# A two-layer hybrid model on one core: preparation of the later attentions moved into layer norms, and edge sums with a chain one round late

**Profiler page.** How to read it: one execution, slowest core, us unless ns; L and a number is a source line. 1 busy time by engine, 2 the same in 40 slices (tenths; PEclk the granted TensorE clock), 3 DMA queues, 4 the chain that set the end, 5 groups by cost and what they waited for, 6 DMA issues and landing times. The chain is left out here.

```text
span 2908.1 us, 49908 instructions
## 1 busy us (share of the span) xinstructions
PE 2029.8 (70%) x17461; PEld 1395.8 (48%) x17461; DVE 1775.8 (61%) x3469; ACT 1350.9 (46%) x2103; POOL 796.3 (27%) x510
## 2 busy tenths in 40 slices
PE   0476659956755656992677677777657798989868
PEld 0244349943533445991344444444434455555545
DVE  2566633344278443336799999999944666666643
ACT  1111115432100223541799999999932244444441
POOL 0100037140000007343477766777500200000000
PEclk7688759986877557995899999998868799999989
DMA  7000013220011002321000000000010000000001
GB/s 208 1 0 0 0 33 111 64 66 29 0 61 55 0 1 86 91 76 50 14 8 8 10 8 9 8 8 10 2 20 0 10 9 9 9 9 9 9 10 29
DMA packets 146295, 82.97 MB, mean 29 GB/s; under 512 B 80025, under 2 KB 136226, under 8 KB 145698
## 3 DMA queue, kind: packets, MB, share of 16 engines
q1 hardware_dynamic: 137890, 63.40, 8.4%
q0 software_dynamic: 8192, 16.79, 2.0%
HBM read 46.97 MB, written 29.29 MB: 26 GB/s over the span
## 5 line engine op out<-in xcount | busy, mean ns | idle before, releaser
L1788 POOL TENSOR_TENSOR hyp_log_u<-hyp_log_u,hyp_log_e 128x1024 f32<-128x1024 f32 x144 | 340.4, 2364 | 221.8 <-ACT hyp_log_u L1730 218.4
L511 POOL DMA_INDIRECT sent<-all_xn,moe_place x128 | 126.0, 984 | 815.1 <-DVE moe_place L674 776.7
L2715 DVE TENSOR_REDUCE dot_least<-dot_q_ps 128x1 f32<-128x128 f32 (+3 forms) x512 | 243.1, 489 | 150.2 <-PE dot_q_ps L2535 144.1
L621 ACT ACTIVATE moe_h<-moe_h_ps,all_b 128x128 f32<-128x128 f32 x680 | 194.2, 368 | 211.8 <-PE moe_h_ps L565 211.7
L1877 DVE COPY_PREDICATED hyp_dist<-hyp_near,hyp_log_u 128x1024 f32<-128x1024 uint16 x144 | 268.2, 1862 | 0.0
L2670 ACT ACTIVATE dot_weights<-dot_k_ps 128x1024 f32<-128x1024 f32 x160 | 163.8, 1024 | 124.6 <-PE dot_k_ps L2565 121.9
L1590 PE MATMUL hyp_e_ps<-hyp_nq_marked,hyp_nk 128*128 128x64 bf16 (+3 forms) x768 | 154.5, 264 | 74.6 <-ACT hyp_log_e L1724 27.9
L1600 PE MATMUL hyp_n_ps<-hyp_nq_plain,hyp_nk 128*128 128x64 bf16 (+3 forms) x768 | 115.9, 261 | 128.3 <-DVE hyp_dist L1872 128.3
L1846 DVE TENSOR_SCALAR_CACHE_REDUCE hyp_near<-hyp_e_ps 128x1024 bf16<-128x1024 f32 x144 | 175.9, 1222 | 32.6 <-PE hyp_e_ps L1591 23.9
L565 PE MATMUL moe_h_ps<-moe_xt,moe_up_weights 128*128 128x128 f32 x1360 | 185.4, 281 | 7.1 <-DVE moe_xt L700 6.5
L1872 DVE SCALAR_TENSOR_TENSOR hyp_dist<-hyp_n_ps,hyp_half_curve,hyp_log_e 128x1024 f32<-128x1024 f32 x144 | 184.3, 1280 | 1.7 <-ACT hyp_log_u L1730 1.7
(11 more groups left out here) (474 smaller groups left out, 4910.1 us busy)
## 6 DMA issues: line engine op xcount, KB each, us to landing
moe_xs<-sent SPq DMA_DIRECT2D x38, 256.0 KB, 3.2
returned<-moe_ys SPq DMA_DIRECT2D x38, 256.0 KB, 2.4
nys_edge_cols<-in_L_attn_b_adj_cols SPq DMA_DIRECT2D x16, 512.0 KB, 3.6
dot_ks<-dot_kraw SPq DMA_DIRECT2D x128, 32.0 KB, 1.9
sent<-in_x SPq DMA_DIRECT2D x4, 736.0 KB
sent<-in_x SPq DMA_DIRECT2D x2, 1248.0 KB
all_W<-in_L_ffn_W SPq DMA_DIRECT2D x1, 2048.0 KB
sent<-all_xn,moe_place POOLq DMA_INDIRECT x128, 2.2
```

Source lines behind the costliest of these rows:

```text
L621: ins = nc.scalar.activation(h[:, n % 3, j, :], h_ps[:, n % 2, j, :], ACT.Relu, bias=W["b1"][:, bass.ds(e * HC + j, 1)])
L1788: nc.gpsimd.tensor_tensor(a, a, log_e2[:, t % 2], ALU.add).then_inc(sum_done, 1)
L2715: nc.vector.tensor_reduce(least[:, G % 2, i, j:j + 1], o[:, 0:(i + 1) * P], AX.X, ALU.max, negate=True).then_inc(max_done, 1)
```

**Timings so far.**

| what | us |
|---|---|
| median of 3 runs (2901.2 to 2907.19) | 2902.27 |
| the profiled execution, its time / its span | 2910.25 / 2908.1 |
| busy: TensorE, VectorE, ScalarE, GpSimd | 2029.8, 1775.8, 1350.9, 796.3 |
| edge sums: block opens / ScalarE's last copy | 810.6 / 958.4 |
| layer norm ahead of the hyperbolic stage: table load starts / square root starts / stage opens | 1346.2 / 1355.4 / 1366.3 |
| hyperbolic stage: first matmul / first score | 1374.7 / 1395.3 |
| layer norm ahead of the dot stage: table load starts / square root starts / stage opens | 2229.7 / 2239.5 / 2250.3 |
| dot stage: first matmul / first score | 2261.6 / 2270.7 |
| one ScalarE pass of 128x1024, float32 | 1.0 to 1.1 |
| one VectorE reduction of 128x512 / 128x128 from PSUM | 0.69 / 0.28 |

**Task.**

```python
# landmark attention: 16384 edges, 1024 nodes, 32 channels
data = (enc @ wq) @ (enc @ wk).T / sqrt(32)
A_raw = segment_sum(adj_vals * data[adj_rows, adj_cols], adj_rows, n)
...
# hyperbolic attention, 16 heads of 8
q, k, v = xn @ Wq.T, xn @ Wk.T, xn @ Wv.T
diff_sq = max(|q|^2 - 2 q.k + |k|^2, 0)
...
# dot attention, 16 heads of 8
q, k, v = split(xn @ w_qkv, 3)
out = softmax(causal(q @ k.T / sqrt(8))) @ v @ w_out + b_out
```

**Change tried.** Loads: the four-fold copies of Wq and Wk of both attentions are no longer loaded; the plain weights are, and VectorE makes the copies at the start of the stage. The loads of the hyperbolic stage go from the first layer norm to the one ahead of their stage, those of the dot stage one layer norm later. The tiles that must be zero are allocated ahead of that layer norm, and ScalarE fills them there. The edge sums are unrolled; ScalarE converts the columns; VectorE's chain of a round is put between the marks of the next.

```diff
-def layernorm(nc, stage, X, XT, K, loads=(), kept=None):
+def layernorm(nc, stage, X, XT, K, loads=(), kept=None, zeros=()):
...
             nc.scalar.preload_act_table(ACT.Sqrt)
+            for a in zeros:
+                nc.scalar.activation(a, K["zero"].to_broadcast(list(a.shape)), ACT.Copy)
             for k in range(2):
                 act.sem_inc(copied[k], 1)
...
 # edge sums, TensorE
+                for r in range(ROUNDS):
+                    take(r)
+                    if r:
+                        add_up(r - 1)
+                add_up(ROUNDS - 1)
 # edge sums, ScalarE
+                for r in range(ROUNDS):
+                    act.wait_ge(cols_loaded[r % 2], 16 * (r // 2 + 1))
+                    if r >= 2:
+                        act.wait_ge(at_col_ready, r - 1)
+                    nc.scalar.activation(cols[:, r % 2], edge_cols[:, r % 2, :], ACT.Copy).then_inc(cols_ready, 1)
 # edge sums, VectorE
-                        nc.vector.tensor_scalar(cols[:], edge_cols[:, k, :], float(T - 1), None, ALU.min).then_inc(cols_ready, 1)
...
+                def mark_cols(r, c):
+                    ins = nc.vector.tensor_scalar(at_col[:, r % 2, c, :], cols[:, r % 2], float(T - 1), K["index"][:, c:c + 1], ALU.min, ALU.is_equal)
...
+                for r in range(ROUNDS + 1):
+                    new, old = r < ROUNDS, r > 0
+                    if new:
+                        dve.wait_ge(cols_ready, r + 1)
+                        if r >= 2:
+                            dve.wait_ge(take_ready, r - 1)
+                        mark_cols(r, 0)
+                    if old:
+                        dve.wait_ge(take_ready, r)
+                        nc.vector.tensor_reduce(taken[:], take_ps[:].rearrange("p a b n -> p (a b) n")[:, :, 0:3 * QK_DIM].rearrange("p e (s d) -> p e d s", s=3), AX.X, ALU.add).then_inc(taken_read, 1)
+                        o = parts[:, (r - 1) % 2]
+                    if new:
+                        mark_cols(r, 1)
+                        mark_cols(r, 2)
+                    if old:
+                        dve.wait_ge(taken_read, r)
...
+                        nc.vector.tensor_tensor(taken[:], taken[:], val, ALU.mult).then_inc(step, 1)
...
+                    if new:
+                        mark_cols(r, 3)
+                        if r >= 2:
+                            dve.wait_ge(summed, r - 1)
+                    if old:
+                        dve.wait_ge(step, n.before + n.n)
+                        nc.vector.tensor_copy(o[:, :, 0, :], taken[:]).then_inc(step, 1)
+                        n.n += 1
+                    if new:
+                        mark_rows(r, 0, 2)
...
 # load_hyperbolic
-            parts += [(W[n][:, g, j], a[:, j:j + 1, :].to_broadcast([C, 4, DH])) for j in range(PER)]
     parts += [(W[tile][:], D[f"L1_attn_a_{n}T"]) for n, tile in (("Wq", "plain_q"), ("Wk", "plain_k"), ("Wv", "Wv"), ("Wo", "Wo"))]
+    zeros = [W["ks"][:].rearrange("p a b c d -> p (a b c d)").bitcast(F32), W["nk"][:].rearrange("p a b c -> p (a b c)").bitcast(F32)]
+    zeros += [W[n][:].rearrange("p a b c d -> p (a b c d)") for n in ("v9", "v9_pair")]
 # hyperbolic_fast
-            nc.gpsimd.memset(ks[:], 0.0).then_inc(emptied, 1)
-            for tile in (v9, v9_pair):
-                nc.gpsimd.memset(tile[:], 0.0).then_inc(cleared, 1)
-            nc.vector.tensor_scalar(Wq[:], Wq[:], -2.0, None, ALU.mult).then_inc(scaled, 1)
+            nc.vector.tensor_scalar(copies_of(Wq), head(plain_q), -2.0, None, ALU.mult)
+            nc.vector.tensor_copy(copies_of(Wk), head(plain_k)).then_inc(scaled, 1)
-            nc.vector.memset(nk[:], 0.0).then_inc(emptied, 1)
 # dot
-            nc.gpsimd.memset(ks[:], 0.0).then_inc(emptied, 1)
-            nc.gpsimd.memset(v32[:], 0.0).then_inc(cleared, 1)
-            pool.wait_ge(cleared, 1)
             nc.gpsimd.memset(v32[:, :, :, :, DH:DH + 1], 1.0).then_inc(cleared, 1)
             pool.wait_ge(loaded, W["loads"])
             nc.gpsimd.tensor_tensor(X[:], X[:], bo[:, None, :].to_broadcast([P, TILES, C]), ALU.add).then_inc(biased, 1)
...
 # dot, VectorE
+            dve.wait_ge(loaded, W["loads"])
+            for i, w in enumerate((Wq, Wk)):
+                ins = nc.vector.tensor_copy(w[:].rearrange("c g j r n -> c (g j) r n"), W["qkv"][:, i * C:(i + 1) * C].rearrange("c (a n) -> c a n", n=DH)[:, :, None, :].to_broadcast([C, HEADS, 4, DH]))
+            ins.then_inc(replicated, 1)
             nc.vector.memset(shift[:], 0.0)
             nc.vector.tensor_copy(ident[:], K["ident"])
 # program
-                    loads = [(expert_weights["loaded"], expert_loads), (hyperbolic_weights["loaded"], hyperbolic_loads)]
+                    loads = [(expert_weights["loaded"], expert_loads)]
+                if i == HYPERBOLIC:
+                    loads = [(hyperbolic_weights["loaded"], hyperbolic_loads)]
```

More of the change, by code:

```diff
@@ L20 @@
 LAST_MIXTURE = 3
-BEFORE_DOT = 5
+HYPERBOLIC, DOT = 4, 6
 HEADS = 16
@@ L76, in constants @@
     at["rooms"] = np.broadcast_to(np.arange(40)[None, :], (P, 40))
+    at["zero"] = np.zeros((P, 1))
     at["ones"] = np.ones((P, P))
@@ L1158, in landmark_attention @@
             count = s.sb("count", [P, T], F16)
-            cols = s.sb("cols", [P, ROUND * P], F16)
+            cols = s.sb("cols", [P, 2, ROUND * P], F16)
             at_col = s.sb("at_col", [P, 2, QT, ROUND * P], BF16)
@@ L1163, in landmark_attention @@
             parts = s.sb("parts", [P, 2, ROUND, 3, QK_DIM], BF16)
-            nothing, blank = s.sb("nothing", [P, 3 * QK_DIM], BF16), s.sb("blank", [P, T], BF16)
             turn_ps, take_ps, sum_ps = s.ps("turn_ps", [P, 2, P]), s.ps("take_ps", [P, 2, ROUND // 2, P]), s.ps("sum_ps", [P, T])
-            rows_ready, turned, prepared, cols_ready, at_col_ready, at_row_ready, take_ready, taken_read, parts_ready, summed, step, total = (
-                s.sem(n) for n in ("rows_ready", "turned", "prepared", "cols_ready", "at_col_ready", "at_row_ready", "take_ready", "taken_read", "parts_ready", "summed", "step", "total"))
+            rows_ready, turned, cols_ready, at_col_ready, at_row_ready, take_ready, taken_read, parts_ready, summed, step, total = (
+                s.sem(n) for n in ("rows_ready", "turned", "cols_ready", "at_col_ready", "at_row_ready", "take_ready", "taken_read", "parts_ready", "summed", "step", "total"))
             cols_loaded = [s.sem(f"cols_loaded{k}") for k in range(2)]
@@ L1173, in _ @@
             def _(sp):
[L1174 to L1178, removed]
+                for r in range(ROUNDS):
+                    if r >= 2:
+                        sp.wait_ge(cols_ready, r - 1)
+                    a = D["L0_attn_b_adj_cols"][r * ROUND * P:(r + 1) * ROUND * P]
+                    sp.dma_start(edge_cols[:, r % 2, :], a[None, :].to_broadcast([P, ROUND * P])).then_inc(cols_loaded[r % 2], 16)
             @block.tensor
@@ L1184, in _ @@
                 nc.tensor.transpose(turn_ps[:, 1, :], edge_vals[:], K["ident"]).then_inc(turned, 1)
[L1185 to L1202, removed]
@@ L1203, in _, with take @@
-                nc.tensor.matmul(sum_ps[0:3 * QK_DIM, :], nothing[:], blank[:], start=False, stop=True).then_inc(total, 1)
+                def take(r):
+                    pe.wait_ge(at_col_ready, r + 1)
+                    if r:
+                        pe.wait_ge(taken_read, r)
+                    for e in range(ROUND):
+                        for c in range(QT):
+                            ins = nc.tensor.matmul(take_ps[:, e // 4, e % 4, 0:3 * QK_DIM], at_col[:, r % 2, c, e * P:(e + 1) * P],
+                                                   keys[:, c].rearrange("p s d -> p (s d)"), start=(c == 0), stop=(c == QT - 1))
+                    ins.then_inc(take_ready, 1)
@@ new lines, in add_up @@
+                def add_up(r):
+                    pe.wait_ge(at_row_ready, r + 1)
+                    pe.wait_ge(parts_ready, r + 1)
+                    for e in range(ROUND):
+                        ins = nc.tensor.matmul(sum_ps[0:3 * QK_DIM, :], parts[:, r % 2, e].rearrange("p s d -> p (s d)"), at_row[:, r % 2, e, :],
+                                               start=(r == 0 and e == 0), stop=(r == ROUNDS - 1 and e == ROUND - 1))
+                    ins.then_inc(summed, 1)
+                for r in range(ROUNDS):
+                    take(r)
+                    if r:
+                        add_up(r - 1)
@@ L1205, in _ @@
+                add_up(ROUNDS - 1)
             @block.scalar
             def _(act):
-                act.wait_ge(total, 1)
+                for r in range(ROUNDS):
+                    act.wait_ge(cols_loaded[r % 2], 16 * (r // 2 + 1))
+                    if r >= 2:
+                        act.wait_ge(at_col_ready, r - 1)
+                    nc.scalar.activation(cols[:, r % 2], edge_cols[:, r % 2, :], ACT.Copy).then_inc(cols_ready, 1)
+                act.wait_ge(summed, ROUNDS)
```

(137 more changed lines are left out.)

**Outcome.** New time over old: 0.9707, so faster.

The changed kernel takes 2819.04 us (median of 4 runs, 2816.79 to 2820.14), against 2904.53 us before: a ratio of 0.9707, 95% interval 0.9692 to 0.9721, so 85.5 us less. The profiled execution took 2819.17 us, its span is 2817.3 us.

The account below looks back on a forecast made before the run. The kernel was taken as a row of stages, each worth its own last wait, with VectorE the limit in the edge sums. Gains of 32 + 38 + 5 + 1 = 76 us gave 2826 us, range 2812 to 2842.

Parts of the forecast that it names:

- The first layer norm: First layer norm: ScalarE idles 32.4 us while SyncE issues broadcast loads; taking them out gains about 32 us.
- The row on which the forecast rested: End of the first layer norm: ScalarE idle from 38.8 to 71.2 us while SyncE issues broadcast loads of hyperbolic weights.
- The edge sums: Edge sums: VectorE limits the 8.5 us round; 2.2 us less in 16 rounds, 35 us, plus 3 at the start.
- a filling of VectorE's waits: Edge sums: marks fill the waits of VectorE's chain, within a round counted at 6.1 us, with some waits 6.3.
- The start of the edge sums: Start of the edge sums: the loads wait no longer, 3 us gained.
- The hyperbolic stage: Hyperbolic stage and layer norm ahead: about 6.5 us and 1 gained, 1.5 to 2.5 lost to ScalarE's fills: net 5.
- The gain to the first score: Start of hyperbolic stage: without GpSimd's fill, VectorE's 6.96 us cast loses about 6.5 us, the copies behind 1.
- ScalarE's fills: Layer norm ahead of the hyperbolic stage: fills take some 9 us and hold its square root up by 1.5 to 2.5.
- The dot stage: Start of dot stage: GpSimd's 9.07 us bias sum holds the casts up as the fills did: 0 to 1 us gained.
- The way to a slower end: Edge sums: two-operation compare loses its rate (up to 43 us more), unrolled code starves TensorE for as much: 2912 us.

**Why the prediction was right, and where its steps were off.**

The main cause of the 85.5 us is two things. The first layer norm was held open by SyncE issuing 38 transfers of weights that were not needed until much later: 32.2 us. The edge sums became 41.2 us shorter, because VectorE has less to do in a round, TensorE's gather no longer stands behind its own sums, and VectorE's chain, one round late, no longer waits for the gather.

**The first layer norm: 32 us forecast, 32.2 measured.** With the 38 transfers issued there again, into tiles that nothing reads, the stage took 52.7 us and the kernel 2853.0; with the six plain loads there, 22.4 and 2819.3. So it was the 32 broadcast transfers that the change does without, and the new place of the six adds 2.3 us at most. The row on which the forecast rested was SyncE's: an unbroken run of issues while every other engine was idle. The Trainium skill, page "Perfetto Trace Analysis", section "What DMA-bound means", names an issuing engine whose track is solid with transfers as a bound by descriptor generation. The trace agrees with its kind, but besides issues of 0.42 to 0.58 us it shows a single one of 9.8 us among the broadcast transfers of the kernel before (9.9 with the 38 put back). Why SyncE stood still there stays open.

**The edge sums: 38 us forecast, 41.2 measured, by a count that was right only with the new order.** The forecast counted VectorE's passes (6.1 us a round, 6.3 with waits; measured 5.97) and said that TensorE ends inside the round. That was read from a round of 8.5 us, in which VectorE waited 0.25 us for the gather (8.0 us over all 16 rounds). The mean round before was 8.67 us long, as the 16 conversions start between 816.9 and 946.9 us, so a round gained 2.7 us and not the 2.2 that were forecast; that 38 came close to 41.2 is in part luck, as this made up for a gain at the start that did not come. With VectorE's work cut but the chain left in its own round, the kernel took 2854.8 us: TensorE did not end inside a shorter round, and VectorE waited 20.0 us for it. The waits came where sums took 3.6 us instead of 1.9, at the lower of TensorE's clocks, with the next gather queued behind them. With the gather put ahead of the sums alone the kernel took 2832.0 us. By the length of the stage, and added in this order, fewer passes with the unrolled code brought 11.0 us, TensorE's order 16.8, and the chain one round late 13.5. The forecast had the order down only as a filling of VectorE's waits.

**The start of the edge sums: 3 us forecast, nothing came.** The first column marks start 7.1 us after the block opens, before and after. The loads are issued 2 us earlier, but the first lands 5.9 us after its issue and not 4.3, and ScalarE's conversion then takes 1.06 us where VectorE's took 0.69. Why the load lands later stays open.

**The softmax behind the edge sums, not forecast: 1.7 us.** Its two groups of matmuls took 2.08 and 1.71 us before and 1.12 and 0.95 after. The granted clock in this stage was 0.50 before and 0.96 after, and with the old edge sums put back the stage was 5.98 us long again. It is not a sure gain: with the six loads put into the first layer norm, and the same edge sums as in the change, the clock was 0.67 and the stage took 5.06.

**The hyperbolic stage: 5 us net forecast, 7.4 measured.** The gain to the first score was mis-sized, 8.6 us and not 7.5, and ScalarE's fills held the layer norm up by 1.2 us and not 1.5 to 2.5. The mechanism held, as far as the trace shows: with GpSimd's fill gone, a cast that had taken 6.96 us beside it took 0.37, and the first matmul came 6.7 us earlier. About 1 us more was overlooked: VectorE's own fill of 3.47 us had put off the keys, so that SyncE was still issuing their transfers when the rows on which the first score waits were ready (1388.51 us, issued from 1389.56). In the changed kernel those go out at once (1304.29 and 1304.32). No run put the fills back alone.

**The dot stage: 0 to 1 us forecast, 0.3 measured.** The step of the forecast held: the fills are gone there as well, but GpSimd's sum over 128x4096 moved up into their place, and VectorE's copy of 128x512 that came behind it took 9.02 us. With that sum held back until VectorE's small tiles were made, the copy took 0.41 us, the first matmul came 8.6 us earlier, and the kernel took 2813.0. The Trainium skill, page "SBUF — State Buffer", section "Who interferes with whom", states that VectorE's copies, in their mode of two ports, and GpSimd share a port pair that the first to issue holds for its whole instruction. By that rule the copy ends with the sum, and the trace agrees: 0.3 us after it.

**The way to a slower end did not happen.** The forecast feared that the compare with two operations loses its rate and that the unrolled code starves TensorE. The compare takes 0.48 us as the one with one operation did, and what TensorE waits for in a round is VectorE's marks and parts, 1.2 to 1.3 us each time.

In all 76 us were forecast and 85.5 measured. Of the 9.5 between, the edge sums with the softmax make 4.9 us and the hyperbolic stage 2.4; the rest is within the spread of the executions, as the median of the kernel before is itself 2.3 us above the one from which the forecast started.

**What to carry to other kernels.**

A block that ends when all engines are through ends late when one engine is only issuing: look there for a solid run of transfers beside idle engines, and read what their issue takes (here 32 us for 38 transfers, and 2.3 for six). Before work is taken off the engine that bounds a loop, ask how late the other engine may come when its clock is low, and let that engine serve the next round's request before it finishes the last round's sums. Taking away a fill that holds up small work helps only if the next long instruction of the same engine does not move up into its place: order that one behind the small work on the path.

**What the runs showed of the hardware that was not expected.**

TensorE's granted clock in the edge sums did not go with its busy time. In 60 us it was busy for 34.65 us at a clock of 1.00 with the chain late, and for 35.06 us at 0.80 with the chain in its own round; the work was not the same, 402 matmuls in the first case and 293 in the second, as many of these took longer. In the first case its idle stretches were 1.2 to 1.3 us long, in the second 3.2 to 3.3 us where it waited for the chain. The idle stretch alone does not say what follows: behind 3.18 us the sums of one round took 1.90 us, at the higher clock, and those of another 3.52. What decides it stays open.

The hyperbolic stage took 753.0, 753.7, 755.5, 757.8, 759.6, 769.2 and 769.3 us in the seven profiles whose code is the same there. So a difference of 12 us between two single profiles of it says nothing of a change: of the 12.7 us by which the profiles before and after differ there, only the 8.6 us ahead of its first score are put down to the change.
